# Reordering VectorE's and PE's work inside a step of a graph attention kernel

**Profiler page.** How to read it: one execution, slowest core, us unless ns; L and a number is a source line. 1 busy time by engine, 2 the same in 40 slices (tenths; PEclk the granted TensorE clock), 3 DMA queues, 4 the chain that set the end, 5 groups by cost and what they waited for, 6 DMA issues and landing times.

```text
span 1266.2 us, 17327 instructions
## 1 busy us (share of the span) xinstructions
PE 963.2 (76%) x5001; PEld 795.0 (63%) x5001; DVE 788.4 (62%) x2671; ACT 113.1 (9%) x341; POOL 914.2 (72%) x881
## 2 busy tenths in 40 slices
PE   5811886877868868778788788787988878877977
PEld 5811675756756756666566566565766666666756
DVE  6823675666655755666657657666666566665754
ACT  5700000000000000000000000000000000000000
POOL 3347777777777777777777777777777777777760
PEclk8555798998988989988998998889888888888889
DMA  9676565665655755756656556565565565655630
GB/s 236 175 184 171 135 179 139 154 163 135 158 161 134 178 138 141 174 134 159 158 136 173 142 140 175 137 157 159 140 163 148 143 171 136 156 159 137 161 90 14
DMA packets 181334, 191.28 MB, mean 151 GB/s; under 512 B 130668, under 2 KB 146065, under 8 KB 181303
## 3 DMA queue, kind: packets, MB, share of 16 engines
q0 software_dynamic: 45376, 118.06, 35.6%
q1 hardware_dynamic: 132365, 71.41, 23.0%
q10 hardware_dynamic: 3572, 1.57, 0.6%
HBM read 177.41 MB, written 13.93 MB: 151 GB/s over the span
## 4 chain that ended last, share of the span: by engine, by line
POOL 68%; issue 21%; PE 3%; DMA 1%; DVE 1%; POOLq 0%; ACT 0%; PEldq 0%
POOL gathered_rows L800 68%; PE acc L841 2%; DMA gathered_rows<-node_table,index 1%; DVE wts L979 1%; PE z_ps L872 0%; POOLq L798 0%; PE r_ps L855 0%; PE aggT_ps L863 0%; POOLq L744 0%; POOLq L60 0%; ACT agg L917 0%; POOLq L727 0%; DVE r L989 0%; POOLq L738 0%; ACT index L901 0%
## 5 line engine op out<-in xcount | busy, mean ns | idle before, releaser
L800 POOL DMA_INDIRECT gathered_rows<-node_table,index x850 | 889.4, 1046 | 259.8 <-issue 257.8
L841 PE MATMUL acc<-gathered_rows,wts 125*125 125x257 f32 x2876 | 751.3, 422 | 0.5 <-DVE wts L979 0.5
L841 PEld LDWEIGHTS acc<-gathered_rows,wts 125*125 125x125 f32 x2876 | 590.7, 210 | 108.0 <-DVE wts L979 0.9
L979 DVE TENSOR_SCALAR wts<-iota,rel,ex 125x125 f32<-125x125 f32 x1438 | 373.8, 369 | 14.6 <-ACT ex L924 14.3
L855 PE MATMUL r_ps<-ident,r 125*17 125x125 f32 x50 | 16.0, 320 | 218.0 <-DVE r L989 218.0
L855 PEld LDWEIGHTS r_ps<-ident,r 125*17 125x17 f32 x50 | 4.8, 97 | 237.6 <-DVE r L989 181.2
L1005 DVE TENSOR_TENSOR o<-z_ps,x_all 125x256 f32<-125x256 f32 x50 | 21.2, 425 | 188.4 <-PE z_ps L872 188.4
L989 DVE TENSOR_TENSOR r<-gathered_rows,ee 125x17 f32<-125x17 f32 x50 | 9.2, 184 | 189.7 <-DMA gathered_rows<-node_table,index 189.7
L827 PEld LDWEIGHTS d_ps<-d_now,is_dst 125*125 125x125 bf16 x1452 | 94.9, 142 | 32.0 <-DVE d_now L952 26.8
L827 PE MATMUL d_ps<-d_now,is_dst 125*125 125x3 bf16 x1452 | 92.8, 198 | 26.2 <-DVE d_now L952 26.2
L950 DVE TENSOR_SCALAR is_dst<-dst_bc,node_id 125x2125 bf16<-125x2125 int16 x153 | 73.4, 537 | 23.9 <-DMA dst_wide<-dst_pad 21.5
(11 more groups left out here) (107 smaller groups left out, 444.6 us busy)
## 6 DMA issues: line engine op xcount, KB each, us to landing
dst_bc<-dst_pad SPq DMA_DIRECT2D x51, 531.2 KB
ef<-in_edge_attr SPq DMA_DIRECT2D x50, 476.0 KB
gathered_rows<-node_table,index POOLq DMA_INDIRECT x850
x_all<-in_x SPq DMA_DIRECT2D x10, 560.0 KB
out<-o SPq DMA_DIRECT2D x50, 112.0 KB
node_table<-hs POOLq DMA_DIRECT2D x4, 755.9 KB, 14.3
ef<-in_edge_attr SPq DMA_DIRECT2D x50, 55.2 KB
node_table<-hs POOLq DMA_DIRECT2D x5, 503.9 KB, 12.8
```

The lines of the kernel that those rows point to most:

```text
L800: pool.indirect_dma_start(out=rows[:, s, j, :], **on_row(table, index[:, s, j:j + 1])).then_inc(gathered[s], 16)
L841: mm = nc.tensor.matmul(acc[:, w.c % 2, 0:F + 1], wts[:, n, :], rows[0:CH, chunk // G % UNROLL, chunk % G, 0:F + 1], start=(n == first), s ...
L979: ins = nc.vector.tensor_scalar(wts[:, n, :], iota[:, at:at + WN], rel[:, h, b:b + 1], ex[:, h, b:b + 1], ALU.is_equal, ALU.mult)
```

**Timings so far.**

| profiled execution | us |
|---|---|
| its own time | 1267.95 |
| span of the profile | 1266.2 |
| POOL busy | 914.2 (72%) |
| PE busy | 963.2 (76%) |
| PEld busy | 795.0 (63%) |
| DVE busy | 788.4 (62%) |
| ACT busy | 113.1 (9%) |

**Task.**

```python
h = relu(layernorm(x))                       # x: 6250 x 256 f32
z = h @ W.T
logits = (z @ a_src)[src] + (z @ a_dst)[dst] + edge_attr @ a_e   # 106250 edges, edge_attr has 64 columns
e = leaky_relu(logits, 0.2)
m = segment_max(e, dst)                      # maximum over the edges of a target node
ex = exp(e - m[dst])
alpha = ex / segment_sum(ex, dst)[dst]
out = x + segment_sum(alpha[:, None] * z[src], dst)
```

**Patch.** On VectorE, the edge terms of the next block (ef_a, ee, and the signal `prepared` that lets a later load start) leave `prepare` and come last in the step, behind the weights. Adding x (o) moves from ahead of the scans to between the last part of the previous window's weights and this block's weights. On PE, the two small transposes into both_ps move from behind z, the targets and, in the last steps, a part of the sums to ahead of z.

```diff
--- before.py
+++ after.py
@@ -865,6 +865,12 @@
                         mm.then_inc(agg_turned, 1)
                     if has(k, -1, NW):
                         sums(w, 1)
+                    if has(k, 0, NB):
+                        wait(pe, top_made, k.times(1, 1))
+                        wait(pe, both_made, k.times(1))
+                        pe.sem_inc(pe_at, 1)
+                        nc.tensor.transpose(both_ps[:, 0, :], r_wide[:, k.c % 2, HALO:HALO + CH], ident[0:G, 0:G])
+                        nc.tensor.transpose(both_ps[:, 1, :], top[:], ident[0:G, 0:G]).then_inc(both_turned, 1)
                     if has(k, -2, NW):
                         wait(pe, aggT_kept, k.times(1, -1))
                         wait(pe, o_made, k.times(1, -2))
@@ -878,12 +884,6 @@
                     late = 2 if k.i is not None or k.c < NB - 2 else 3
                     if has(k, -1, NW) and late == 3:
                         sums(w, 2)
-                    if has(k, 0, NB):
-                        wait(pe, top_made, k.times(1, 1))
-                        wait(pe, both_made, k.times(1))
-                        pe.sem_inc(pe_at, 1)
-                        nc.tensor.transpose(both_ps[:, 0, :], r_wide[:, k.c % 2, HALO:HALO + CH], ident[0:G, 0:G])
-                        nc.tensor.transpose(both_ps[:, 1, :], top[:], ident[0:G, 0:G]).then_inc(both_turned, 1)
                     if has(k, -1, NW):
                         for part in range(late, 5):
                             sums(w, part)
@@ -938,8 +938,7 @@
                     h = k.c % 2
                     n_loads = 4
                     if has(k, 0, NW):
-                        dve.wait_ge(loaded[h], 16 * n_loads * k.turns(2, 2) if k.i is None
-                                    else 16 * n_loads * k.turns(2, 2))
+                        dve.wait_ge(loaded[h], 16 * n_loads * k.turns(2, 2))
                     else:
                         dve.wait_ge(loaded[h], 16 * (n_loads * k.turns(2) + 2))
 
@@ -954,13 +953,15 @@
                     wait(dve, fall_made, k.times(2))
                     nc.vector.tensor_tensor(fall[:], dst_wide[:, h, 0:WIDE - 1], dst_wide[:, h, 1:WIDE],
                                             ALU.subtract).then_inc(fall_made, 1)
+                    dve.wait_ge(fall_made, k.times(2, 1))
+                    nc.vector.tensor_scalar(cut[:, h, :], fall[:], BIG, None, ALU.mult).then_inc(fall_made, 1)
+
+                def edge_terms(k):
+
+                    h = k.c % 2
                     if has(k, 0, NW):
-
                         nc.vector.tensor_tensor(ef_a[:], ef[:, h], ae_bc[:].unsqueeze(1).broadcast_to([CH, G, FE]),
                                                 ALU.mult).then_inc(ef_a_made, 1)
-                    dve.wait_ge(fall_made, k.times(2, 1))
-                    nc.vector.tensor_scalar(cut[:, h, :], fall[:], BIG, None, ALU.mult).then_inc(fall_made, 1)
-                    if has(k, 0, NW):
                         dve.wait_ge(ef_a_made, k.times(1, 1))
                         nc.vector.tensor_reduce(ee[:, h, :], ef_a[:], AX.X, ALU.add).then_inc(ee_made, 1)
                     dve.wait_ge(fall_made, k.times(2, 2))
@@ -999,14 +1000,10 @@
                         nc.vector.tensor_reduce(d_dst[:], d_ps[:, h, 0:3 * G].rearrange("p (g c) -> p g c", c=3), AX.X, ALU.add).then_inc(d_kept, 1)
                         wait(dve, wts_made, k.times(5, -2))
                         nc.vector.tensor_copy(rel[:, h, :], rel_all[:, bass.ds(k.times(G), G)]).then_inc(rel_kept, 1)
-                    if has(k, -2, NW):
-                        dve.wait_ge(z_made, k.times(1, -1))
-                        wait(dve, stored[h], 32 * k.turns(2, -2))
-                        nc.vector.tensor_tensor(o[:, h, :], z_ps[:], x_all[:, bass.ds(k.times(1, -2), 1), :]
-                                                .rearrange("p a f -> p (a f)"), ALU.add).then_inc(o_made, 1)
                     if has(k, 0, NB):
 
                         dve.wait_ge(r_wide_in[h], 16 * k.turns(2, 2))
+                        dve.wait_ge(fall_made, k.times(2, 2))
                         nc.vector.tensor_tensor_scan(fwd[:, 1:HALO + CH], cut[:, h, 0:HALO + CH - 1],
                                                      r_wide[:, h, 1:HALO + CH], -BIG, ALU.add, ALU.max)
                         nc.vector.tensor_tensor_scan(bwd[:, WIDE - 2:HALO - 1:-1], cut[:, h, WIDE - 2:HALO - 1:-1],
@@ -1029,12 +1026,20 @@
                         dve.wait_ge(rel_kept, k.times(1, 1))
                     if has(k, -1, NW):
                         weights(k.plus(-1), EARLY)
+                    if has(k, -2, NW):
+                        dve.wait_ge(z_made, k.times(1, -1))
+                        wait(dve, stored[h], 32 * k.turns(2, -2))
+                        nc.vector.tensor_tensor(o[:, h, :], z_ps[:], x_all[:, bass.ds(k.times(1, -2), 1), :]
+                                                .rearrange("p a f -> p (a f)"), ALU.add).then_inc(o_made, 1)
                     if has(k, 0, NW):
                         for part in range(EARLY):
                             weights(k, part)
+                    if has(k, 1, NB):
+                        edge_terms(k.plus(1))
 
                 def body():
                     prepare(Step(0))
+                    edge_terms(Step(0))
                     steps(dve, one)
 
                 if_sorted(dve, body)
```

**Forecast.** The prediction took GpSimd's gathers as the bound. Taking 0.4 to 0.5 us off each of about 48 steps, some 20 us, plus about 1 us at the end, it forecast 1247 us, range 1227 to 1276.

**Effect.** The edit cost 12.5% of the run time.

The changed kernel takes 1426.86 us (median of 4 executions, 1423.36 to 1427.72) against 1266.44 us: ratio 1.1251, 95% interval 1.1219 to 1.1283, so 12.5% slower. It lies far above the forecast range.

The account below looks back on a forecast made before the run.

Parts of the forecast that it names:

- The step that failed: Inside a step: VectorE and PE idle waiting for gathered rows, so finishing scans, transposes or weights earlier gains nothing by itself.
- the gathers set the pace: Between 200 and 1150 us, GpSimd's 703 gathers and fixed gaps fill the stretch: 1.353 us each, 23.0 us a step.
- The rival: Late-released loads crowd r_wide's transfer, the maximum comes too late: 0.4 us more per step, 1287 us; slower had chance 0.16.
- The gain that was forecast: Gathers beside ef_a, moved to the step's end: 0.4 to 0.5 us off each of about 48 steps, some 20 us.
- the loss at the new place: Gather starting during ef_a behind the weights: loses 0.7 to 0.8 us, against 1.2 us at the old place.
- The end of the kernel: After the last gather, small transposes no longer stand behind z (0.86 us) and sums (2.28 us): about 1 us gained.

**Why the prediction was wrong.**

**The main cause.** The change lets the next loads go only at the end of a step, and SyncE issues them ahead of r_wide, so about 1 MB of loads runs beside r's small trip through HBM (written as r_pad, read back as r_wide). From the issue of r's write to the issue of the read back it takes 5.4 us instead of 1.9 us. PE's queue now has the transposes that need this trip ahead of z and targets, so PE stands idle for it, 4.0 us per step, and then z and targets run at a lower granted clock (0.71 and 0.50 in two steps, where the kernel before had 1.00) and take 4.95 us on average instead of 2.8 us. PE's later sums come late, and the weight tiles wait for them: 3.7 us per step (139.5 us in 38 steps, where the kernel before had no such wait):

```profile
DVE wts L980 <- PE acc L841: 139.5, 74, 3.3
```

Behind the weights lie the edge terms, 2.6 us, and only then the next r. The loop from r to r is 26.4 us, the gathers need 23.0 or less, and the kernel follows the loop. It is shown by one edit: with the whole change kept and only the loads issued behind r_wide, the kernel took 1243.6 us instead of 1426.9 us.

**None of the three parts does it alone.** With PE's order put back and the rest kept it was 1272.3 us, though r's trip still took 5.9 us; with the edge terms and the loads' release put back, 1253.9 us; with the edge terms put back and the loads' release left at the end, 1337.2 us. So the loss needs the crowding and PE's order together; the two cost 5.4% without the edge terms behind the weights, and these add another 90 us. A loop that is shorter than the gathers costs nothing, so what one part costs depends on the others, and the three savings (155 us by PE's old order, 173 us by the edge terms and the release at their old place, 183 us by the loads behind r_wide) do not add up. Adding x late stayed in all four kernels and was not tested by itself; two of the four are faster than the kernel before, so it does not make the loss alone.

**The step that failed: idle time taken as room without limit.** The prediction said that the gathers set the pace, that VectorE and PE are idle each step, and so that the order inside a step gains nothing by itself. That was read rightly, but its other side was not summed up: what a new order may cost before the gathers stop setting the pace. In the kernel before, between 200 and 1200 us:

```profile
DVE o L1005 <- PE z_ps L872: 166.8, 44, 5.3
DVE r L989 <- DMA gathered_rows<-node_table,index: 147.9, 43, 4.9
```

VectorE waited 147.9 us in 43 steps for gathered rows, 3.4 us a step: its loop took 23.0 - 3.4 = 19.6 us. The change put 2.6 us of edge terms, 0.4 us of adding x and 3.7 us of waiting for PE into that loop, 6.7 us: twice the room. The scans no longer wait for z and for adding x, which could have paid for this, and did not: from r to the first scan it was 9.2 us before, when VectorE waited for z, and 9.1 us after, when it waited for r_wide. With the loads moved behind r_wide it is 5.8 us.

**The rival was named, and mis-sized.** The prediction named crowding of r_wide's transfer by the late loads, so that the maximum comes too late, as the way to a slower kernel, at 0.4 us a step and 1287 us, and gave slower a chance of 0.16. What the loads slow is r's write to r_pad, by 3.5 us; from the issue of r_wide to the first scan it is 2.6 us with the loads ahead of it and 2.8 us with the loads behind it. And from r to the first scan nothing was lost (9.2 and 9.1 us). The step got 3.4 us longer because the wait falls on PE's queue too, with z, targets and three parts of the sums behind it, which that term left out. It also left out that the loads come nearer to r once r no longer waits for gathered rows: in the second step of the changed kernel r still waited 7.7 us for them, and the loads went out 8.9 us ahead of r (119.33 and 128.23 us); in the next r did not wait, and they went out about 1 us ahead of it, as from then on (149.54 and 150.87 us, 601.05 and 602.15 us).

**The gain that was forecast is there, and was covered.** A gather that starts while ef_a (edge_attr * a_e, on VectorE) runs is held up until ef_a ends. At the old place that made it 2.15 us long in a usual step instead of 0.95 us, and 2.12 us on average. At the new place, in the kernel with the loads behind r_wide, two of them took 1.58 and 1.33 us, and all 44 between 200 and 1200 us 1.55 us on average. The mean gather fell from 1049 to 1016 ns, which over the 17 of a step is about the 0.5 us by which the step got shorter (22.5 instead of 23.0 us), and the time was 1243.6 us, where the prediction had 1247 us for the change as a whole. It took the loss at the new place as 0.7 to 0.8 us from an average over all phases; it measured 0.6 us. Where in ef_a the gather starts comes out of the whole step and not of ef_a's place alone: with the edge terms and the loads' release put back and the rest of the change kept, it took 1.86 us on average at the old place. In the changed kernel gathers are cheaper too (1000 ns), but over its whole span GpSimd waits 188.0 us for free slots.

The Trainium skill says, in "SBUF — State Buffer", section "Who interferes with whom", that a VectorE instruction with two SBUF inputs contends with a GpSimd instruction that reads SBUF. The trace agrees with that sentence: ef_a, with both inputs in SBUF, stretches a gather, and in the kernel before the 43 gathers that started during ee, which has one input of the same size, took 0.96 us. The same section reports a probe in which tensor_tensor did not stall a DMA; the 2.15 us measured here say otherwise for an indirect gather.

**The end of the kernel**, where the two small transposes no longer stand behind z and a block of sums, was forecast to gain about 1 us, and from the last r to the end it is 34.9 us instead of 35.9 us.

**What to carry to other kernels.**

When an engine off the critical path gets work or a new order, measure its own loop, from one release by the slow engine to the next, and compare the sum of what is added with the wait that stands there now; beyond that wait every microsecond counts in full. When a signal moves, look up which transfers it releases and what small transfer on the critical loop they will then run beside: issue bulk loads behind it. An engine's in-order queue should not hold work that is ready behind an instruction that waits for a round trip through memory.

**What the runs showed of the hardware.**

A write of 8.3 KB that ACT issues is slowed by loads that SyncE issues: 1.9 us to the read's issue with the loads elsewhere, 5.4 us beside them, though they are on different queues. The Trainium skill says in "DMA: Bandwidth & Descriptors", section "Issuing engines are not separate DMA queues", that DMAs started by different engines run on the same 16 DMA engines and interleave; the trace agrees.

PE paid for its wait a second time. The clock granted in stretches of the changed kernel (start and end, us, then busy us and count of PE, PEld, DVE, ACT and POOL, then the granted clock as a share of 2.4 GHz, the DMA share and GB/s): sums ahead of the wait; z and targets behind the wait of 2.4 us in that step; z and targets behind the wait of 5.2 us in the next:

```profile
605.64:608.65 3.01, 3.01 (x14) 2.31 (x14) 0.00 (x0) 0.37 (x1) 1.91 (x2) 1.00 0.48 166
...
611.44:615.03 3.59, 3.59 (x34) 3.43 (x35) 3.20 (x13) 0.42 (x2) 2.72 (x3) 0.71 0.42 110
...
638.34:643.34 5.00, 5.00 (x35) 4.53 (x35) 4.60 (x19) 0.31 (x2) 3.78 (x5) 0.50 0.47 130
```

In the kernel before, the same work without a wait ahead of it:

```profile
615.30:617.95 2.65, 2.64 (x34) 2.38 (x32) 1.35 (x4) 0.00 (x0) 2.04 (x3) 1.00 0.45 106
```

At the full clock, 2.4 GHz, z and targets take 2.65 us; after the longer wait the granted clock is 0.50, 1.2 GHz, and they take 5.00 us. The 2.35 us come on top of the wait, in a place where the sums and the weights stand behind them. The kernel before had such waits too, but ahead of r_ps: in the step of the r at 631.85 us PE waited 5.82 us for r, and the 12 sums behind it took 4.18 us at a granted clock of 0.66 instead of 2.83 us at 1.00 a step earlier. There the gathers set the pace, and it cost nothing.
